# Cross-attention keys: one projection for all heads, spread to their rows through DRAM

## The diff under test

The eight items `ck` become two, `kc`: one matmul per batch projects the keys of all 16 heads with the plain weights (reordered so that a head's 8 rows of the four groups lie together). ScalarE adds the bias, GpSimd rounds, VectorE takes the remainder into a tile `low`. SyncE stores the rounded part twice and the remainder once into a DRAM array whose layout is that of `k_cross`, and loads the array back whole; the first rows of each strip (ones for the first strip, zeros for the others) are copied into it at the start. The wait of `pass1` is on that load. Self-attention and the cross-attention's queries are computed as before. The lists of all engines are in a new order, among it that of the DMA queue and of GpSimd below; `NP_TILES` goes from 12 to 11.

```diff
-NP_TILES = 12
+NP_TILES = 11
...
+SPREAD = (("kc", 0), ("kc", 1))
...
+        k_rows = {("kc", b): nc.dram_tensor(f"k_rows{b}", [128, G, S], F32, kind="Internal").ap() for b in range(B)}
...
-            sp.dma_start(pw[:, CK], proj[:, CK]).then_inc(ld_pw[CK], 16)
+            sp.dma_start(cw[:, :, :], plain).then_inc(ld_cw, 16)
             sp.dma_start(c_sb[:, 4:8, :], ctok[:, 4:8, :]).then_inc(ld_c[1], 16)
             sp.dma_start(pw[:, CQ], proj[:, CQ]).then_inc(ld_pw[CQ], 16)
+            for n in k_rows:
+                sp.dma_start(k_rows[n].rearrange("(j r) g c -> j r (g c)", r=STRIP)[:, 0:MAX_ROWS, :],
+                             edge[:, :, 0:G * (S if n[0] == "kc" else L)]).then_inc(ld_edge, 16)
...
+            def store(kind, b, k):
...
+                    i, at = ((0, 2, 1) if to_q else (0, 1, 2))[k], slice(0, width(item))
+                rest = i == (1 if to_q else 2)
+                place = (q_place if to_q else k_rows)[item].rearrange("(j r) g c -> j (r g) c", r=STRIP)
+                place = place[:, G * (MAX_ROWS + DH * i):G * (MAX_ROWS + DH * (i + 1)), :]
+                if rest:
+                    sp.wait_ge(split_ready, j + 1)
+                    sp.dma_start(place, low[:, at].bitcast(F32)).then_inc(lo_out[item], 16)
+                else:
+                    sp.wait_ge(part_ready, j + 1)
+                    sp.dma_start(place, part[:, j % STAGES, at].bitcast(F32)).then_inc(hi_out[item], 16)
+
+            def spread(kind, b, k):
+
+                item = (kind, b)
+                sp.wait_ge(hi_out[item], 64 if kind == "sc" else 32)
+                sp.wait_ge(lo_out[item], 32 if kind == "sc" else 16)
+                if kind == "kc" or kind == "sc" and k == 0:
+                    op = k_cross if kind == "kc" else k_self
+                    sp.wait_ge(ld_edge, 16 * len(k_rows))
+                    sp.dma_start(op[:, b].rearrange("p g c -> p (g c)").bitcast(F32), k_rows[item].rearrange("r g c -> r (g c)")
+                                 ).then_inc(k_in[item], 16)
+                    return
...
-            set_q(0, 0, 1, 0); set_q(0, 0, 1, 1); set_q(0, 0, 1, 2); set_q(0, 0, 1, 3); load_w2(0); load_w2(1); load_w2(2)
-            load_w2(3); load_w2(4); load_w2(5); load_w2(6); load_w2(7); set_q(0, 1, 0, 0); set_q(0, 1, 0, 1)
-            set_q(0, 1, 0, 2); set_q(0, 1, 0, 3); set_q(0, 1, 1, 0); set_q(0, 1, 1, 1); set_q(0, 1, 1, 2); set_q(0, 1, 1, 3)
-            load_w1(0); load_w1(1); set_q(1, 0, 1, 0); set_q(1, 0, 1, 1); set_q(1, 0, 1, 2); set_q(1, 0, 1, 3); load_w1(2)
...
+            set_q(0, 0, 1, 0); set_q(0, 0, 1, 1); set_q(0, 0, 1, 2); set_q(0, 0, 1, 3); set_q(0, 1, 1, 0); set_q(0, 1, 0, 0)
+            set_q(0, 1, 0, 1); set_q(0, 1, 0, 2); set_q(0, 1, 0, 3); set_q(0, 1, 1, 1); set_q(0, 1, 1, 2); set_q(0, 1, 1, 3)
+            store("kc", 0, 0); store("kc", 0, 1); store("kc", 0, 2); spread("kc", 0, 0); store("kc", 1, 0)
+            store("kc", 1, 1); store("kc", 1, 2); spread("kc", 1, 0); load_w2(0); load_w2(1); load_w1(0); load_w2(2)
+            load_w2(3); load_w2(4); set_q(1, 0, 1, 0); set_q(1, 0, 1, 1); set_q(1, 0, 1, 2); load_w2(5); load_w2(6)
...
+            first_parts("kc", 1); set_max_rows(2, 3); set_max_rows(3, 0); set_max_rows(3, 1); set_max_rows(3, 2)
+            set_max_rows(3, 3); first_parts("cq", 0, 1); zero_max_rows(1, 1); cut_w1(0); set_max_rows(4, 0)
+            set_max_rows(4, 1); cut_w1(1); zero_max_rows(1, 0); cut_w1(2); power("y", 1); set_max_rows(5, 0)
...
             def split(*item):
                 j = SPLITS[item]
+                dve.wait_ge(part_ready, j + 1)
+                if item in SPREAD:
+                    w = slice(0, width(item))
...
+                    nc.vector.tensor_tensor(low[:, w], flat[:, j % STAGES, w], part[:, j % STAGES, w].bitcast(F32),
+                                            ALU.subtract).then_inc(split_ready, 1)
+                    return
...
+            norm_latents(0); norm_latents(1); split_direct("sq", 0, 0, 0); split_direct("sq", 0, 0, 1); context_stats(0)
+            split("sq", 0, 1); split_direct("sk", 0, 0, 0); split_direct("sk", 0, 0, 1); maxima(0); maxima(1)
...
-                elif kind == "ck":
-                    _, b, g = item
-                    pe.wait_ge(ld_pw[CK], 16)
-                    wait_read(pe, ("cT", b))
-                    last = mm(m, pw[:, CK, g, :], cT[:, :])
+                elif kind == "kc":
+                    pe.wait_ge(ld_cw, 16)
+                    wait_read(pe, ("cT", item[1]))
+                    last = mm(m, cw[:, CK, :], cT[:, :])
...
-                    wait_split(pe, ("ck", b, groups[0]) if a else ("sk", b, groups[0] // 2))
+                    if a or ("sc", b) in SPREAD:
+                        pe.wait_ge(k_in[("kc" if a else "sc", b)], 16)
+                    else:
+                        wait_split(pe, ("sk", b, groups[0] // 2))
```

More of the change, by code:

```diff
@@ L31 @@
 BIAS = MAX_ROW + 4
-FC1_B = BIAS + 4 * G
+PLAIN_B = BIAS + 3 * G
+FC1_B = PLAIN_B + 4
 NCOLS = FC1_B + E * NC1
-SK, SQ, CK, CQ = range(4)
+SK, SQ, CQ, CK = range(4)
 SV, SO, CV, CO = range(4)
@@ L45 @@
 S1_BANKS, S2_BANKS = 3, 2
[L49 to L54, removed]
+BANKS = """xT.0 sq.0.0 sq.0.1 sk.0.1 sk.0.0 xT.1 sq.1.1 sq.1.0 vs.0 cT.0 sk.1.1 cv.0 kc.0 vs.1 m.0 sk.1.0 m.1 m.2 oT.0.0.1
+oT.0.0.0 aT.0.0 m.3 op.0.0 cT.1 kc.1 yT.0 cv.1 cq.0.0 cq.0.1 m.4 oT.0.1.0 oT.0.1.1 aT.0.1 op.0.1 m.5 yT.1 cq.1.0
+cq.1.1 m.6 m.7 m.8 m.9 oT.1.0.0 oT.1.0.1 m.10 aT.1.0 op.1.0 wT.0 m.11 rt.0 gT.0 bb.0 oT.1.1.0 oT.1.1.1 aT.1.1
+op.1.1 wT.1 rt.1 gT.1 bb.1"""
+SPLITS = """sq.0.1 sk.0.1 sq.1.1 sq.1.0 sk.1.1 kc.0 sk.1.0 kc.1 cq.0.1 cq.1.0 cq.1.1"""
 NORMS = """x.0 x.1 c.0 c.1 y.0 y.1 w.0 w.1"""
@@ L61, in places, with xattn_moe @@
     return {(kind, *map(int, at)): n for n, (kind, *at) in enumerate(words)}
+SPREAD = (("kc", 0), ("kc", 1))
 DIRECT = (("cq", 0, 0), ("sk", 0, 0), ("sq", 0, 0),)
 MISC, SPLITS, NORMS = places(BANKS), places(SPLITS), places(NORMS)
-def xattn_moe(nc, x, ctx_in, proj, attn_w, cols, rows, rb, w1, w2, rw, b2, ident, tri, out):
+LOWS = {n: k for k, n in enumerate(n for n in SPLITS if n in SPREAD)}
+def xattn_moe(nc, x, ctx_in, proj, plain, attn_w, cols, rows, rb, w1, w2, rw, b2, ident, tri, edge, out):
     with ExitStack() as stack:
@@ L81, in xattn_moe @@
         c_sb = sb("c_sb", [128, B * 4, D])
-        pw = sb("pw", [128, 4, G, 128])
+        pw = sb("pw", [128, 3, G, 128])
+        cw = sb("cw", [128, 4, D])
         aw = sb("aw", [128, 4, D])
@@ L137, in xattn_moe @@
         acc = x1
+        k_rows = {("kc", b): nc.dram_tensor(f"k_rows{b}", [128, G, S], F32, kind="Internal").ap() for b in range(B)}
+        k_rows[("sc", 1)] = nc.dram_tensor("k_rows_self", [128, G, L], F32, kind="Internal").ap()
+        q_place = {n: nc.dram_tensor(f"q_place_{n[0]}", [128, G, L], F32, kind="Internal").ap() for n in SPREAD if n[0] != "kc"}
         s1 = ps("s1", [128, S1_BANKS, 512])
@@ L147, in xattn_moe @@
         ld_c = [sem(f"ld_c{b}") for b in range(B)]
-        ld_pw = [sem(f"ld_pw{k}") for k in range(4)]
+        ld_pw = [sem(f"ld_pw{k}") for k in range(3)]
+        ld_cw, ld_edge = sem("ld_cw"), sem("ld_edge")
         ld_aw, ld_col, ld_row, ld_rb = sem("ld_aw"), sem("ld_col"), sem("ld_row"), sem("ld_rb")
@@ L168, in xattn_moe @@
         max_rows = sem("max_rows")
+        hi_out = {n: sem(f"hi_out_{n[0]}{n[1]}") for n in SPREAD}
+        lo_out = {n: sem(f"lo_out_{n[0]}{n[1]}") for n in SPREAD}
+        k_in = {n: sem(f"k_in_{n[0]}{n[1]}") for n in k_rows}
+        q_in = {n: [sem(f"q_in_{n[0]}{j}") for j in range(4)] for n in q_place}
         strips = {n: sem(f"strips_{n[0]}{n[1]}{n[2]}") for n in DIRECT}
@@ L209, in split_parts, with width @@
         def split_parts(item):
-            kind, b, i = item
-            if kind == "ck":
-                return CK, LO_K, [(slice(0, S), i)], k_cross[:, b, i, :]
+            kind, b, *i = item
+            if kind == "kc":
+                return None, [(slice(0, S), PLAIN_B + CK)], None
+            if kind == "sc":
+                return None, [(slice(0, L), PLAIN_B + SQ), (slice(L, 2 * L), PLAIN_B + SK)], None
+            if kind == "cc":
+                return None, [(slice(0, L), PLAIN_B + CQ)], None
             which, mask, op = {"sk": (SK, LO_K, k_self[:, b]), "sq": (SQ, LO_Q, q_rows), "cq": (CQ, LO_Q, q_rows)}[kind]
-            return (which, mask, [(slice(L * k, L * (k + 1)), 2 * i + k) for k in range(2)],
-                    op[:, 2 * i:2 * i + 2, :].rearrange("p g c -> p (g c)"))
+            return (mask, [(slice(L * k, L * (k + 1)), BIAS + G * which + 2 * i[0] + k) for k in range(2)],
+                    op[:, 2 * i[0]:2 * i[0] + 2, :].rearrange("p g c -> p (g c)"))
+        def width(item):
+            return L if item[0] == "cc" else 512
         block = stack.enter_context(nc.Block())
@@ L246, in set_q @@
                              ).then_inc(q_set[(a, b, i)][j], 16)
+            def store(kind, b, k):
+                item = (kind, b)
```

(150 more changed lines are left out.)

146 lines of the change are left out of this document (54 added, 92 removed).

## The computation

```python
q = _ln(latents, sa_ln_g, sa_ln_b)
x = latents + _mha(q, q, sa_in_w, sa_in_b, sa_out_w, sa_out_b)
qc = _ln(x, ca_q_ln_g, ca_q_ln_b)
kv = _ln(tokens, ca_kv_ln_g, ca_kv_ln_b)
x = x + _mha(qc, kv, ca_in_w, ca_in_b, ca_out_w, ca_out_b)
return _fuse_moe(x, moe_ln_g, moe_ln_b, router_w, router_b, e_fc1_w, e_fc1_b, e_fc2_w, e_fc2_b)
# _mha: softmax(q k^T / sqrt(8)) v for each head, then the output projection
# _fuse_moe: x + sum over the 2 best experts of gate * (gelu(ln(x) W1 + b1) W2 + b2)
```

## Where the time went without the edit

| | |
|---|---|
| median of 3 runs | 196.27 us |
| profiled execution | 197.05 us |
| its span in the trace | 195.3 us |
| mean granted clock of TensorE | 0.965 |
| busy TensorE / VectorE / ScalarE / GpSimd | 177.5 / 125.0 / 120.8 / 83.4 us |
| chain that ended last | PE 67%, DVE 22%, issue 6% |
| DMA | 8.27 MB, mean 42 GB/s |

### Its profile

One profiled execution on the slowest core, in us unless ns is written; L12 is line 12 of the kernel. 1 busy time (PEld: TensorE's weight loads), 2 busy tenths in 40 slices (PEclk: granted clock), 3 DMA queues, 4 the chain that ended last, 5 costly groups with the idle time before them and its releaser, 6 DMA issues.

```text
span 195.3 us, 3769 instructions
## 1 busy us (share of the span) xinstructions
PE 177.5 (91%) x1282; PEld 128.8 (66%) x1282; DVE 125.0 (64%) x302; ACT 120.8 (62%) x245; POOL 83.4 (43%) x133
## 2 busy tenths in 40 slices
PE   6443899989999988999999999989999999999993
PEld 5333679655584634537455556535999999999993
DVE  2279979985798799999889789334227333221212
ACT  4950357877748762658868688796942896147340
POOL 2067926964697829977968233130001000000000
PEclk9875589999999999999999999999999999999999
DMA  5930018640000001131130000000000000000000
GB/s 106 278 108 0 2 40 262 211 124 27 3 0 0 3 0 40 61 104 55 40 125 28 0 0 3 0 0 3 0 0 5 2 0 3 19 9 3 0 0 27
DMA packets 7506, 8.27 MB, mean 42 GB/s; under 512 B 1208, under 2 KB 4800, under 8 KB 7488
## 3 DMA queue, kind: packets, MB, share of 16 engines
q1 hardware_dynamic: 6784, 7.68, 13.0%
q10 hardware_dynamic: 704, 0.36, 0.9%
HBM read 6.60 MB, written 0.26 MB: 35 GB/s over the span
## 4 chain that ended last, share of the span: by engine, by line
PE 67%; DVE 22%; issue 6%; DMA 1%; ACT 1%; POOL 1%; DVEq 0%; POOLq 0%
PE s L708 38%; PE avp L708 17%; DVE negmax L529 10%; PE misc L708 8%; DVE q_op L578 2%; DMA x_sb<-x_dram 1%; DVE stats L503 1%; PE misc L748 1%; DVE q_rows L551 1%; DVE negmax_parts L538 1%; DVE own_part L561 1%; DVE negmax_parts L537 1%; PE misc L755 1%; PE misc L724 1%; POOL rstd L274 1%
## 5 line engine op out<-in xcount | busy, mean ns | idle before, releaser
L529 DVE TENSOR_REDUCE negmax<-s 128x1 f32<-128x512 f32 (+1 forms) x96 | 60.2, 682 | 6.8 <-PE s L708 6.5
L427 ACT ACTIVATE probs<-s 128x512 f32<-128x512 f32 x96 | 53.6, 594 | 14.6 <-PE s L708 13.7
L312 POOL TENSOR_SCALAR q_op<-negmaxT,col 8x256 fp32r<-8x256 f32 x64 | 31.7, 507 | 17.8 <-ACT negmaxT L415 17.8
L437 ACT ACTIVATE probs<-s,col 128x256 f32<-128x256 f32 x64 | 24.8, 483 | 15.9 <-PE s L708 12.5
L708 PE MATMUL s<-k_cross,q_op 128*128 128x512 f32 x64 | 26.6, 439 | 1.6 <-DVE negmax L529 1.1
L708 PE MATMUL s<-q_op,k_cross 128*128 128x512 f32 x64 | 26.6, 441 | 0.6 <-ACT probs L427 0.5
L367 ACT ACTIVATE flat<-misc,col 128x256 f32<-128x256 f32 (+1 forms) x26 | 13.0, 538 | 15.2 <-PE misc L708 13.7
L274 POOL TENSOR_TENSOR rstd<-veps,mhalf 128x2 f32<-128x2 f32 (+1 forms) x8 | 6.7, 835 | 30.7 <-DVE veps L508 30.6
L708 PE MATMUL s<-k_self,q_op 128*128 128x256 f32 x64 | 14.4, 339 | 5.8 <-DVE k_self L563 5.7
L708 PE MATMUL s<-wT_hi,w_hi 128*128 128x256 f32 x64 | 19.0, 297 | 0.0
L708 PEld LDWEIGHTS s<-k_cross,q_op 128*128 128x128 f32 x64 | 12.0, 188 | 9.7 <-issue 4.1
(11 more groups left out here) (99 smaller groups left out, 291.7 us busy)
## 6 DMA issues: line engine op xcount, KB each, us to landing
w_sb<-w_dram SPq DMA_DIRECT2D x16, 256.0 KB, 3.2
q_op<-q_rows SPq DMA_DIRECT2D x24, 48.0 KB
pw<-proj_dram SPq DMA_DIRECT2D x4, 256.0 KB, 7.4
c_sb<-ctx_in_dram SPq DMA_DIRECT2D x2, 256.0 KB, 8.6
aw<-attn_w_dram SPq DMA_DIRECT2D x1, 256.0 KB, 8.5
out_dram<-x SPq DMA_DIRECT2D x2, 128.0 KB, 1.8
x_sb<-x_dram SPq DMA_DIRECT2D x1, 128.0 KB, 2.8
x_sb<-x_dram ACTq DMA_DIRECT2D x1, 128.0 KB, 7.4
```

The source lines that it names most:

```text
L312: nc.gpsimd.tensor_scalar(q_op[0:MAX_ROWS, b, groups[gi], j, :], negmaxT[:, u % 2, L * gi:L * (gi + 1)].bitcast(F32), col[0:MAX_ROWS, MAX_ ...
L427: nc.scalar.activation(probs[:, n % NP_TILES, :], s2[:, n % S2_BANKS, :], ACT.Exp, scale=SCALE).then_inc(probs_ready, 1)
L437: last = nc.scalar.activation(probs[:, 2 * (n % 3) + cp, L * q:L * (q + 1)], fc1_ring[f % 4][:, L * q:L * (q + 1)], ACT.Gelu, bias=c(FC1_B ...
L529: nc.vector.tensor_reduce(dst, scores, AXX, ALU.max, negate=True).then_inc(s1_read, 1)
```

## Expected

The prediction took VectorE and TensorE to share the limit up to about 67 us, and TensorE to be full from about 130 us. Sum: 196.3 - 4.5 + 1 = 192.8 us, range 188.5 to 197.0.

## On the chip

Change in run time: +3.1%.

The changed kernel took 203.26 us (median of 4 runs, 201.8 to 205.52) against 196.81 us before (4 runs beside it): ratio 1.0313, 95% interval 1.0175 to 1.0451. It is slower. Medians in this document are of all runs, while ratios and intervals leave out runs more than 1.5% above the fastest of their kernel. The profiled execution took 201.8 us, the fastest of the four, with a span of 200.0 us against 195.3 us, so its trace shows 4.7 us of the 6.45 us between the medians.

A forecast was written before the change was run, and what follows sets the result against it.

The forecast's parts named there:

- so the round trip itself should hide: Batch 1's keys through DRAM: they leave near 65 us and are used 20 us or more later, so no cost.
- 4.7 us for the 1 MB load at 221 GB/s: Added key load per batch, off the engines: time at the DMA rate of 30 to 40 us.
- The rival that I named: First expert weight queues behind batch 1's transfers, lands near 80 us: 7 us lost, about 199 us; slower by over 1%: 0.17.
- The gain in the front: Self-attention and key projection, up to about 67 us: six of eight key items removed, 4 to 5 us off the path.
- 4.5 us less 1 us: Front stage: 4.5 us for removed key items, against about 1 us as first scores wait for more VectorE work.
- should reach the end nearly whole: From about 130 us TensorE is full to the end, so the front's gain should nearly all show in kernel time.

## Afterwards

### Why the prediction was wrong

I predicted 192.8 us, in a range of 188.5 to 197.0; the kernel took 203.26 us against 196.81 us.

**Main cause.** Batch 1's three stores to DRAM hold the list of DMA issues for 10.2 us (58.15 to 68.3 us), and everything behind them goes out late and in one crowd. In the kernel before, the first two weights and all of the second kind had been issued by 42.4 us; the change put them behind these stores. GpSimd waits 7.77 us for the first expert weight, the row maxima behind it in its list come late, TensorE stands 6.93 us for them, and starts again at a granted clock of 0.50. With the same slow stores, but the first two and all of the second kind of weights issued ahead of them, the kernel took 197.43 us: 5.8 of the 6.45 us are back. A like wait put into the kernel before, by issuing its first two weights late, cost 4.8 us.

**The step that failed** is "so the round trip itself should hide". I priced the round trip by when the keys are needed, and that part held: no wait of TensorE in the trace is for the load of the keys. The price was in what stands behind the stores in the same list, and the sum put it at nothing. I also took 4.7 us for the 1 MB load at 221 GB/s (the two loads landed 5.1 and 6.2 us after their issue) and gave the stores no time of their own; they moved at 102 GB/s with 0.26 of the DMA engines busy. With the key rows ordered so that the store's outermost dimension is 32 instead of 4, the same bytes moved at up to 379 GB/s, the list stood 2.6 us, and the kernel took 197.71 us. The Trainium skill, page DMA: Bandwidth & Descriptors, section Why a DMA increments its semaphore by 16 and not by 1, says that the sizes of the slowest dimensions of source and destination decide how many engines a transfer gets; the trace agrees (a busy share of 0.26 of the 16 engines with 4, of 1.00 with 32).

**The rival that I named** (the first expert weight queues behind the stores, GpSimd waits for it, and the row maxima and the second pass come late) had the mechanism. I put the weight's landing near 80 us, the loss at 7 us and the time at 199 us; the wait ended at 76.86 us and the time was 203.26. The loss was not priced too low, since the kernel with all weights ahead of the same stores took 197.43 us, 5.8 us less. The time came out low because the 7 us were added to 192.8 us, while with the weights out of the way the kernel takes some 197 us. The rival also named only the first weight: with just the first two weights moved ahead, the kernel still took 200.05 us, as TensorE then stood 2.95 us for query rows that went out at 73.94 us and took 7.12 us behind the key load and five weights. Nor did it count the clock.

**The gain in the front**, the part up to the end of self-attention, was sized too high: I wrote 4.5 us less 1 us. The removed work is gone, as busy time over the whole run fell by 4.9 us on TensorE and 4.6 us on VectorE. The time at which GpSimd starts its first operation after self-attention's second pass shows less, in three pairs of traces in which TensorE was granted a like clock up to 30 us. It is 67.30 us in the changed kernel against 70.23 us in the kernel before with its first two weights issued late (2.9 us), 71.47 us with the faster stores against 72.56 us in the kernel before (1.1 us), and 71.00 us with all weights ahead against 71.03 us in the kernel before without GpSimd's subtractions for the weights' remainders, the clock at 1.00 throughout in both (none). So 0 to 2.9 us came off; why the pairs differ stays open.

**That this gain "should reach the end nearly whole"** failed too. I reasoned from TensorE being full after 130 us and passed over the cross-attention between. With the transfers cured in both ways (faster stores, all weights ahead) the kernel took 196.91 us, ratio 0.999 (0.9944 to 1.0036) to before: its second pass starts earlier (75.5 instead of 79.7 us) and ends no earlier (134.5 instead of 134.1). From the operation of GpSimd just named to the last second-pass matmul it takes 65.0 us (69.55 to 134.5), the kernel before 61.5 us (72.56 to 134.1). VectorE is busy 28.8 of 30 us from 70 to 100 us in both. VectorE's waits behind GpSimd's subtractions explain little of these 3.4 us: with the subtractions left out, the same stretch takes 62.6 us in this kernel and 60.0 us in the kernel before, and they took 195.34 and 194.59 us, without a gain. What is left is the new order of the lists and the tiles for the exponentiated scores going from 12 to 11; neither was tried alone, so what uses up this time stays open.

### What to carry to other kernels

A round trip through DRAM is priced by what its issuing engine holds back, not only by when its data are needed: loads that depend on nothing go ahead of a wait for a landing. Order a store's dimensions so that it uses all DMA engines (here an outermost dimension of 32 instead of 4). Time won in one stage need not reach the end: look at what limits the next stage, and measure new lists apart from the change that they come with.

### What the runs showed of the hardware that was not expected

A store with an outermost dimension of 4 moved 102 GB/s at a DMA share of 0.26; with 32, up to 379 GB/s at 1.00.

After a gap of 6.93 us TensorE's granted clock was 0.50, the level of 1.2 GHz, for some 5 us of work. Sixteen of the value matmuls took 1.90 us at that level, in the run with two weights ahead (there after a gap of 2.95 us), and 1.05 us otherwise.

VectorE's short operations that met a GpSimd subtraction took 1.15 and 1.26 us instead of 0.17. The Trainium skill, page SBUF — State Buffer, section Who interferes with whom, says that an operation of VectorE with two SBUF inputs, or in a mode that uses both ports, can be shut out for the whole of a GpSimd instruction; the trace agrees, since both went back to 0.17 us when the subtractions were left out.
